# The constant under the last root: from an addition on GpSimd to a third group in the variance's aggregate

## What was changed

The statistics get a third group of three numbers behind the two that the hardware writes for a row: a count of 0, a mean of 0, and C * EPS as the sum of squares about the mean. The aggregate reads 9 elements in place of 6, and the variance it gives holds the constant already. The addition on GpSimd and its semaphore are gone. GpSimd fills the third group once, early, and the aggregate waits for that. The constant's own memset is gone; y_stats has 9 columns and stands at another place in the list of buffers, and var_eps and the root's constants have one column each.

```diff
-        root_consts = sb("root_consts", [P, 2])
-        c_eps, c_minus_half = root_consts[:, 0:1], root_consts[:, 1:2]
+        c_minus_half = sb("c_minus_half", [P, 1])[:, :]
...
-        var_eps = sb("var_eps", [P, 2])
+        var_eps = sb("var_eps", [P, 1])
         z_var = sb("z_var", [P, 1])
         logits_half = sb("logits_half", [P, E])
         rstd = sb("rstd", [P, 1])
+        y_stats = sb("y_stats", [P, 9])
         z = sb("z", [P, C])
...
-        y_stats = sb("y_stats", [P, 6])
         y_mv = sb("y_mv", [P, 2])
...
             def layer_norm(x, st, mv, rs, to, names):
                 stats_ready, mv_ready, rstd_ready, ready = (s[n] for n in names)
-                dve.bn_stats(st[:, :], x).then_inc(stats_ready, 1)
+                dve.bn_stats(st[:, 0:6], x).then_inc(stats_ready, 1)
                 dve.wait_ge(stats_ready, 1)
+                dve.wait_ge(s["eps_ready"], 1)
                 dve.bn_aggr(mv[:, :], st[:, :]).then_inc(mv_ready, 1)
...
             pool.memset(ident, 0.0).then_inc(s["eye_zero"], 1)
-            pool.memset(c_eps, EPS)
             pool.memset(c_minus_half, -0.5)
...
             pool.memset(scores[:, :], 0.0)
+            pool.memset(y_stats[:, 6:8], 0.0)
+            pool.memset(y_stats[:, 8:9], C * EPS).then_inc(s["eps_ready"], 1)
             pool.tensor_copy(turn_tab[:, 0, 0:P], ident).then_inc(s["turn_tab_ready"], 1)
...
             pool.wait_ge(s["y_mv_ready"], 1)
-            pool.tensor_tensor(var_eps[:, 1:2], y_mv[:, 1:2], c_eps, ALU.add).then_inc(s["y_var_eps_ready"], 1)
-            pool.wait_ge(s["y_var_eps_ready"], 1)
-            pool.tensor_tensor(y_rstd[:, :], var_eps[:, 1:2], c_minus_half, ALU.pow).then_inc(s["y_rstd_ready"], 1)
+            pool.tensor_tensor(y_rstd[:, :], y_mv[:, 1:2], c_minus_half, ALU.pow).then_inc(s["y_rstd_ready"], 1)
```

More of the change, by code:

```diff
@@ L206, in build @@
             "den_inv_ready", "den_ready", "den_rows_ready", "den_spread", "o_t_ready", "proj_done", "slots_zero",
-            "z_turned", "turn_tab_ready", "z_var_ready", "var_eps_ready", "y_var_eps_ready", "rstd_ready", "z_ready",
+            "z_turned", "turn_tab_ready", "z_var_ready", "var_eps_ready", "eps_ready", "rstd_ready", "z_ready",
             "zT_hi_ready", "zT_lo_ready", "zT_ready", "logits_part", "logits_ready",
```

## The computation

```python
def _layernorm(x, axis=-1, eps=1e-05):
    m = jnp.mean(x, axis=axis, keepdims=True)
    v = jnp.var(x, axis=axis, keepdims=True)
    return (x - m) / jnp.sqrt(v + eps)

x = _layernorm(x + _L0_attn_ref(x, ...), axis=-1)   # windowed attention, 32 heads of 8
x = _layernorm(x + _L0_ffn_ref(x, ...), axis=-1)    # 16 experts, top 4 of them, width 256
```

## The kernel as it stood

| | before |
|---|---|
| median of 3 runs | 79.93 us (79.75 to 81.0) |
| profiled execution, its own time | 79.78 us |
| its span, slowest core (core 6) | 77.9 us |
| spans of the 8 cores | 76.5 to 77.9 us |
| PE busy | 68.1 us (87% of the span) |
| DVE busy | 54.1 us (69%) |
| GpSimd (POOL) busy | 53.6 us (69%) |
| ScalarE (ACT) busy | 42.4 us (54%) |

### One profiled run, no edit

The page is one execution under the profiler, slowest core; times in us unless marked ns, Lnnn a source line. Parts: engine busy times, 40 slices in busy tenths (PEclk is TensorE's granted clock), DMA queues, the critical chain, the costliest instruction groups (busy, mean ns, idle before and its releaser), DMA issues.

```text
span 77.9 us, 1340 instructions; the slowest of 8 cores (76.5 to 77.9 us)
## 1 busy us (share of the span) xinstructions
PE 68.1 (87%) x379; PEld 50.2 (64%) x380; DVE 54.1 (69%) x138; ACT 42.4 (54%) x135; POOL 53.6 (69%) x52
## 2 busy tenths in 40 slices
PE   3992987969998999999999999999999999989500
PEld 1361865546465667877886888888888888856300
DVE  4304467959988827199999989989388777893320
ACT  0611087599989743899468878784832033313000
POOL 7990379999999999599948999999997000000030
PEclk9999999999999999999999999999999999999998
DMA  0988999998999999899999989999985100000001
GB/s 4 233 105 230 334 299 328 339 300 307 340 353 301 228 157 236 332 367 211 239 309 388 353 263 298 302 281 364 292 331 222 54 0 4 0 0 0 0 0 67
DMA packets 6470, 17.08 MB, mean 219 GB/s; under 512 B 768, under 2 KB 1296, under 8 KB 6464
## 3 DMA queue, kind: packets, MB, share of 16 engines
q1 hardware_dynamic: 6080, 16.60, 71.0%
q10 hardware_dynamic: 384, 0.41, 2.7%
HBM read 16.84 MB, written 0.16 MB: 218 GB/s over the span
## 4 chain that ended last, share of the span: by engine, by line
PE 75%; DMA 8%; ACT 5%; DVE 4%; issue 2%; POOLq 1%; SPq 0%; POOL 0%; DVEq 0%
PE bank L474 29%; PE bank L502 19%; DMA w_q<-in_w_q 8%; PE bank L495 5%; PE bank L335 4%; ACT probs L600 4%; PE bank L307 4%; PE bank L345 2%; PE bank L398 1%; PE bank L292 1%; PE bank L381 1%; PE bank L294 1%; PE bank L358 1%; DVE neg_max L726 1%; PE bank L366 1%
## 5 line engine op out<-in xcount | busy, mean ns | idle before, releaser
L927 POOL TENSOR_TENSOR up_lo<-w_up,up_hi 128x1024 fp32r<-128x1024 f32 x16 | 37.7, 2381 | 1.7 <-ACT up_hi L540 1.3
L502 PE MATMUL bank<-w_dn,hid_t 128*128 128x256 f32 x64 | 16.4, 383 | 0.5 <-ACT hid_t L658 0.5
L502 PEld LDWEIGHTS bank<-w_dn,hid_t 128*128 128x128 f32 x64 | 11.8, 189 | 3.6 <-ACT hid_t L658 1.6
L658 ACT ACTIVATE hid_t<-bank 128x256 f32<-128x256 f32 x16 | 5.9, 382 | 14.0 <-PE bank L495 14.0
L600 ACT ACTIVATE probs<-bank,neg_max 128x128 f32<-128x128 f32 x32 | 11.2, 412 | 0.9 <-DVE neg_max L726 0.9
L474 PE MATMUL bank<-up_hi,zT_hi 128*128 128x512 f32 x32 | 11.2, 430 | 0.0
L540 ACT ACTIVATE up_hi<-w_up 128x1024 fp32r<-128x1024 f32 x10 | 10.5, 1050 | 0.0
L799 DVE SCALAR_TENSOR_TENSOR hid<-up,scores,bank 128x256 f32<-128x256 f32 x16 | 7.7, 479 | 4.0 <-DVE up L829 2.4
L474 PE MATMUL bank<-up_lo,zT_hi 128*128 128x512 f32 x32 | 10.2, 398 | 0.0
L474 PE MATMUL bank<-up_hi,zT_lo 128*128 128x512 f32 x32 | 10.0, 395 | 0.0
L939 POOL TENSOR_TENSOR var_eps<-y_mv,root_consts 128x1 f32<-128x1 f32 x1 | 0.2, 192 | 14.0 <-DVE y_mv L779 14.0
(11 more groups left out here) (124 smaller groups left out, 103.7 us busy)
## 6 DMA issues: line engine op xcount, KB each, us to landing
w_up<-in_w_up SPq DMA_DIRECT2D x16, 512.0 KB, 14.5
w_dn<-in_w_dn SPq DMA_DIRECT2D x16, 256.0 KB, 15.9
bias<-bias_kept SPq DMA_DIRECT2D x6, 512.0 KB, 16.5
w_q<-in_w_q SPq DMA_DIRECT2D x1, 256.0 KB, 6.5
w_o_t<-in_w_o_t SPq DMA_DIRECT2D x1, 256.0 KB, 7.5
xT<-in_x_t SPq DMA_DIRECT2D x1, 192.0 KB, 3.4
kv_tab<-in_kv_tab ACTq DMA_DIRECT2D x1, 152.0 KB, 3.8
late_tab<-in_late_tab ACTq DMA_DIRECT2D x1, 152.0 KB, 6.7
```

The source lines that it names most:

```text
L502: m = pe.matmul(b_acc[:, 0:C], hid_t[e % 2][:, c, :], w_dn[e][:, c, :], start=False, stop=e == E - 1 and c == CC - 1)
L927: pool.tensor_tensor(up_lo[e][:, :, :], w_up[e][:, :, :], up_hi[e][:, :, :].bitcast(F32), ALU.subtract).then_inc(s["up_split"], 1)
```

## A guess before measuring

TensorE bounds the kernel up to the last matmul, with a serial tail behind it where the change acts. There 0.27 - 0.05 = 0.22 us is saved, taking 79.93 us to 79.7 us, range 79.4 to 80.1 us.

## Timing with the edit

Change in run time: +1.2%.

The changed kernel took 80.75 us (median of four runs, 80.70 to 80.91); the kernel before, on the same chip, took 79.93, 81.0, 79.75 and 81.03 us. The ratio given is 1.0118, with a 95% interval of 1.0085 to 1.0151, so 1.2% slower.

What follows compares the result with a forecast made beforehand.

Steps and rivals of the forecast that it cites:

- What bounds the kernel: TensorE up to the last matmul, busy 22.68 of 23.20 us from 50.00 to 73.20 us, then a serial tail.
- The removal: In the serial tail, dropping the constant's addition on GpSimd saves 0.27 us, from its start to the root's start.
- Root and hand-overs: In the tail, the root keeps its 0.56 us and starts one hand-over of about 0.08 us behind the aggregate.
- The additions: At the tail's aggregate, three more input elements cost 0.02 us and a second semaphore wait 0.03 us.
- GpSimd's preparation: Early on GpSimd, one tiny memset more; three copies start at most some 0.1 us later, absorbed by the late_tab wait.
- The other side: In the stage TensorE fills, new buffer addresses cost half a per cent, nothing gained in the tail: 80.3 us; no separate chance.
- the last one, from the sum to the time and its range: For the whole kernel, 0.22 us saved takes 79.93 us to 79.7 us, range 79.4 to 80.1 us.

## Looking back

### Why the prediction was wrong

The main cause of the measured 80.75 us is not in the changed instructions. In the profiled execution two of the eight cores ran PE at the lower clock level in the start, after PE had stood idle waiting for the query weights: the granted clock of the slowest core was 0.50 from 8 to 10 us, its four query matmuls took 2.05 us instead of 1.13 us, and it ended at 78.7 us, while the six cores that kept the clock ended at 76.5 to 77.5 us. The other three runs had one or two such cores each by their spans (78.3 to 78.8 us) and mean clocks (0.961 to 0.978); that theirs were slow in the same stretch is an inference. The time of a run is that of its slowest core, so one such core in eight is enough. The kernel before does the same in a part of its runs: 80.59 to 81.34 us in six of 18 runs of a later session, which had such a core, 79.41 to 80.10 us in the twelve others. Its own 81.0 and 81.03 us of the first session lie at that level; no record of their cores was at hand, so that they are of this kind is an inference from the level. The ratio of 1.0118 compares four runs of the one level with two of the other. That all four fell on the high level is bad luck, or a property of that session that stays open: at the share of the kernel before in the later sessions, 11 of 35 runs, it would happen about once in a hundred times (an estimate), and two of the four runs of the kernel before were high there, too.

The experiments bear this out. With PE's idle time filled by five matmuls of zeros, no core of 170 was late (ending at 78.3 us or more), in the two kernels together, where without the fill 30 of 672 were (one of them with only the buffers moved); and the changed kernel was then faster than the kernel before with the same fill, by 0.48 us in the median time (nine and five runs) and 0.36 us in the mean span of a core. With four matmuls moved behind the wait for the query weights in the kernel before, so that PE idled longer, 11 of 32 cores were late and every run took 81.09 us or more (the cores that were not late ended 0.3 us later, too). In the one trace of that kernel two of the three late cores ran at half the pace, but they had not yet reached the full one, where those of the changed kernel fell from it. Repeated unaltered in two later sessions, the changed kernel had ratios of 0.9956 (0.9896 to 1.0016) and 0.9941 (0.9907 to 0.9976) to the kernel before, and its cores that were not late ended 0.22 and 0.26 us earlier in the mean. That work in the idle time keeps the late cores away is shown; what decides on a given core isn't, since in a repeat of the changed kernel a core idled for 1.72 us and kept the clock, and in its first profile one that had idled for 1.63 us lost it.

The page that bears on this is the Trainium skill's "TensorE: Matmul & The Clock Gate", section "Part 1: The HAM clock gate": the matrix engine runs at half or full rate by how busy it has lately been. The trace agrees, with 0.50 and 1.00 as the granted clock, 2.05 and 1.13 us for the same matmuls, and an idle time of 1.63 us ahead of the slow ones. The section "Seeing it yourself" of the same page of the Trainium skill warns that the clock events in a trace have been seen to be unreliable on trn2. The run with the longer idle time agrees: 1.91 us at a recorded 1.00.

Point by point:

- What bounds the kernel: that PE fills the stage from 50 to 73 us (busy for 22.68 of 23.20 us), with a serial tail behind it, was right. It was not the whole answer, as the time is also set by which core is last.
- The removal: the addition is gone, and with it the 0.27 us from its start to the root's, as forecast. Root and hand-overs stayed (root 0.56 us, 0.07 us ahead of it, 0.11 us behind it).
- The additions: 0.02 us for the aggregate's three more elements was right (0.18 to 0.20 us). The estimate of 0.03 us for the second wait in front of it was too high: the aggregate starts 0.04 us behind the statistics with it and without it. The gain in the tail is 0.26 us in place of 0.22 us.
- GpSimd's preparation, with one small memset more: what follows (two copies and an addition, not three copies) starts at 5.18 instead of 5.14 us, and the wait for a transfer (late_tab), still 1.98 us long, takes it up, as forecast.
- The other side, as forecast, was new addresses. With the buffers alone moved, the cores' mean span was 77.13 us against 77.11 us: there is no such effect to be seen. What did bring the slower time, a core late from the start, was named nowhere.
- The step that failed is the last one, from the sum to the time and its range. It took the kernel before's spread of 79.75 to 81.0 us for scatter and ended the range at 80.1 us, below one of the three runs that it gave as the reason for the range. The one run at 81.0 us, over 1 us above the two others, lay on a second level, four times as far off as the effect is large, and the change does nothing against it. The prediction put that level at nothing; in a later session its runs with a late core lay 0.9 to 1.7 us above the median of those without. The median of four runs can fall wholly on it, and did.

### What to carry to other kernels

When the times before are far apart for their number, ask which core was last in each before forecasting a gain of a quarter of a microsecond: here the gain in the tail was forecast to 0.04 us, and the measured time was set by something ahead of it. To compare small changes under such a draw, fill the idle stretch in both kernels, or compare core spans rather than the slowest core. And a constant that a hardware aggregate can take in as one more group, with a count of zero, cost 0.02 us there and saved a step of 0.27 us on another engine.

### What was not expected of the hardware

- A core at half the clock for 3 us (7.5 to 10.5 us) was 1.16 us behind its neighbour at the same line, and one such core in eight sets the time. In the profile of the kernel before every core had the clock at 1.00 in this stretch; PE's waits for the query weights there were up to 1.43 us.
- The same slow pace shows in two forms: with the granted clock recorded at 0.50 on a core that fell from the full pace (2.05 us for the four query matmuls), and with 1.00 recorded on one that had not reached it (1.91 us). The very first matmuls, too, run slowly at a recorded 1.00: eight of 128x512 take 3.60 us, 0.45 us each, where five of the same shape in the filled kernel take 1.35 us, 0.27 us each.
- A semaphore wait that had long been fulfilled cost nothing measurable on VectorE (0.04 us between statistics and aggregate, with one wait or two).
